# Graph attention in groups of 1024 nodes, each group's ending done inside the loop of the next

### What does this kernel compute?

```python
# L0: An = d[:, None] * (adj + I) * d[None, :]
h = relu(An @ (x @ W1) + b1)
x1 = layernorm(x + An @ (h @ W2) + b2)
# L1, on x1:
x_norm = ln(x1, g1, b1)
mask = (adj > 0) | eye(n)
for i in range(2):
    h = x_norm @ ff0_w[i].T
    s_src, s_dst = h @ attn_w[i, :c], h @ attn_w[i, c:]
    e = leaky_relu(s_src[:, None] + s_dst[None, :])
    atten = softmax(where(mask, e, NEG), axis=1)
    att = ln(atten @ h + x1, g2, b2)
    h_next = h_next + elu(att @ ff1_w[i].T) / 2
out = layernorm(x1 + h_next)
```

### What does the change do?

Groups have 1024 nodes (4 for each head) and chunks have 2 source blocks (16 in a group), so one ScalarE tile is 128x1024 and a VectorE mask instruction stays at 128x2048; two PSUM banks hold a group's sums and the groups alternate between two pairs. There is no `head_end`. What followed the sums of a group is cut into steps (`ending`), and each step stands after a fixed chunk of the one or two following groups, also where the following group is of the next head. The loop over both heads is one: the first 4 groups are written out, then a loop of `more * 2 + 1` turns of 4 groups each (one turn when no extra pass is wanted), and only the endings of the last groups stand after it.

Sums are copied as they are, and one multiplication of 128 rows by 128x257 (`mixed`) gives for each node the attention result, its product with the second weight (both kept in `A`), and the denominator, with nodes on the partitions. The residual's product with the second weight (`Z0`, `Z1`) is made beforehand, 16 turns of two multiplications of 128x256. The layer norm on the way is applied as a scale per node. The row of source terms is written to DRAM once and read back broadcast to 128 partitions for each group, where it was a multiplication into `srow`. The clearing of `ref`, `den` and `num` on GpSimd is gone.

```diff
-JC = 4
+WIDE = 1024
+JB = 2
...
+    G = N // WIDE
+    GB = WIDE // P
+    NC = B // JB
+    TS = 4
+    assert C == P and K == 2 and RING == BPG and NI > 3 and NG == 8 and G == 4 and NC == 16
...
+        W = sb("W", [P, 4, B, C], F32)
+        Z0, X1, Z1, ACC = range(4)
-        xnT_acc = sb("xnT_acc", [P, B, C], F32)
...
+        T = sb("T", [P, TS, JB, WIDE], F32)
+        mring = sb("mring", [P, TS, JB, WIDE], U8)
         Yw = sb("Yw", [P, B, C], F32)
-        srow = sb("srow", [P, K, N], F32)
-        Rrow = sb("Rrow", [P, N], F32)
-        ref = sb("ref", [P, N], F32)
-        den = sb("den", [P, N], F32)
-        num = sb("num", [P, N], F32)
-        T = sb("T", [P, TS, JC, GW], F32)
...
-            pool.memset(ref[:, :], 0.0).then_inc(sums_zeroed, 1)
-            pool.memset(den[:, :], 0.0).then_inc(sums_zeroed, 1)
-            pool.memset(num[:, :], 0.0).then_inc(sums_zeroed, 1)
...
+            act.dma_start(s_dram.rearrange("k (b p) -> (k b) p", p=P), s_rows[:, :]).then_inc(s_stored, 16)
...
+            def relus(q, g, c):
+                at = q * (G * NC) + (g * NC + c)
+                act.wait_ge(chunk_done, at_turn(at + 1))
+                if c == 0:
+                    act.wait_ge(row_ready, at_turn(q * G + (g + 1)))
+                for j in range(JB):
+                    last = act.activation(T[:, c % TS, j, :], Rrow[:, g % 2, :], ACT.Relu,
+                                          scale=ratio[:, c * JB + j:c * JB + j + 1], bias=small[:, 8:9])
+                last.then_inc(relu_made, 1)
...
+            def copy_sums(m, k):
+                act.wait_ge(chunk_done, at_turn(m * NC + (NC + TS)))
+                if not (isinstance(m, int) and m == 0):
+                    act.wait_ge(fold_done, at_turn(m * 2))
+                lo = (k % 2) * 2
+                act.activation(numS[:, :], ps[:, lo:lo + 2, :].rearrange("p a n -> p (a n)"), ACT.Copy).then_inc(num_copied, 1)
...
+            def square(m, h, part):
+                u = m * 2 + part
+                act.wait_ge(att_made, at_turn(u + 1))
+                act.sem_inc(act_gate, 1)
+                for i in range(part * BPG, (part + 1) * BPG):
+                    last = act.activation(squares[:, i, :], mix[:, i, bass.ds(1 - h, 1), :].rearrange("p o c -> p (o c)"),
+                                          ACT.Square, accum_out=sumsq[:, i:i + 1])
+                last.then_inc(squared, 1)
...
+            def scale_y(m, h, part):
+                u = m * 2 + part
+                act.wait_ge(rs_ready, at_turn(u + 1))
+                act.sem_inc(act_gate, 1)
+                for i in range(part * BPG, (part + 1) * BPG):
+                    last = act.activation(mix[:, i, bass.ds(1 - h, 1), :].rearrange("p o c -> p (o c)"),
+                                          mix[:, i, bass.ds(h, 1), :].rearrange("p o c -> p (o c)"),
+                                          ACT.Copy, scale=rs[:, i:i + 1])
+                last.then_inc(y_scaled, 1)
...
+            def exp_y(m, h, part):
+                u = m * 2 + part
+                act.wait_ge(y_ready, at_turn(u + 1))
+                act.sem_inc(act_gate, 1)
+                act.activation(mixed_half(part, h), mixed_half(part, 1 - h), ACT.Exp, scale=float(K)).then_inc(exp_y_ready, 1)
...
+            def ending(s, m, h, k, finish):
+                if s == 4:
+                    copy_sums(m, k)
+                if s in (11, 15):
+                    square(m, h, (s - 11) // 4)
+                if s in (12, 16):
+                    scale_y(m, h, (s - 12) // 4)
+                if s in (14, 18):
+                    exp_y(m, h, (s - 14) // 4)
+                if s in (25, 26) and finish:
+                    final_rows(m - 2, k, ACC - 3 * h, s - 25)
...
+            more = more_passes(act)
+            with act.Fori(0, more * 2 + 1) as turn:
+                q = Count(turn, 1, 1)
+                turn_weights(q)
+                for g in range(G):
                     for c in range(NC):
...
+                        relus(q, g, c)
+                        if c == 8:
+                            exp_factor(q, g)
+                        if c == 13:
+                            exp_row(q * G + (g + 1), (g + 1) % 2)
+                        for back in (2, 1):
+                            h = (turn >= more) if g >= back else (turn > more)
+                            ending(c + PHASE * (back - 1), q * G + (g - back), h, (g - back) % G, True)
+            last_phase = Count(more, 2 * G, 2 * G - 1)
+            for s in range(2 * PHASE):
+                if s < PHASE:
+                    ending(s + PHASE, last_phase - 1, 1, G - 2, True)
+                ending(s, last_phase, 1, G - 1, True)
...
+            def take_sums(m, k, part, first_pass):
+                u = m * 2 + part
+                v.wait_ge(fold_done, at_turn(u + 1))
+                blocks = blocks_of(k, part)
+                if first_pass:
+                    v.tensor_copy(A[:, blocks, :], ps[:, 4:4 + BPG, 0:2 * C + 1]).then_inc(fold_read, 1)
+                else:
+                    if part == 0:
+                        v.wait_ge(factor_ready, at_turn(m - (G - 2)))
+                        v.wait_ge(kept, at_turn(m - (G - 2)))
+                    for i, b in enumerate(range(k * GB + part * BPG, k * GB + (part + 1) * BPG)):
+                        last = v.scalar_tensor_tensor(out=A[:, b, :], in0=ps[:, 4 + i, 0:2 * C + 1], scalar=factor[:, b:b + 1],
+                                                      in1=A[:, b, :], op0=ALU.mult, op1=ALU.add)
+                    last.then_inc(fold_read, 1)
+
+            def mix_rows(m, h, k, part):
+                u = m * 2 + part
+                v.wait_ge(fold_read, at_turn(u + 1))
+                v.reciprocal(inv[:, half_of(part)], A[:, blocks_of(k, part), 2 * C]).then_inc(inv_ready, 1)
+                v.wait_ge(inv_ready, at_turn(u + 1))
+                v.sem_inc(dve_gate, 1)
+                for i in range(part * BPG, (part + 1) * BPG):
+                    b = k * GB + i
+                    last = v.scalar_tensor_tensor(out=mix[:, i, :, :], in0=A[:, b, 0:2 * C].rearrange("p (o c) -> p o c", o=2),
+                                                  scalar=inv[:, i:i + 1], in1=W[:, bass.ds(h, 2), b, :],
+                                                  op0=ALU.mult, op1=ALU.add)
+                last.then_inc(att_made, 1)
+
+            def add_bias(m, h, part):
+                u = m * 2 + part
+                v.wait_ge(y_scaled, at_turn(u + 1))
...
+            def elu(m, h, k, part, stage):
+                u = m * 2 + part
+                e = mixed_half(part, h)
+                if stage == 0:
+                    v.wait_ge(exp_y_ready, at_turn(u + 1))
+                    v.sem_inc(dve_gate, 1)
+                    v.tensor_scalar(e, e, 1.0, 1.0 / K, ALU.min, ALU.mult).then_inc(elu_low, 1)
+                elif stage == 1:
+                    v.wait_ge(elu_low, at_turn(u + 1))
+                    v.sem_inc(dve_gate, 1)
+                    v.scalar_tensor_tensor(out=e, in0=e, scalar=-1.0 / K, in1=mixed_half(part, 1 - h),
+                                           op0=ALU.add, op1=ALU.max).then_inc(elu_ready, 1)
+                else:
+                    v.wait_ge(elu_ready, at_turn(u + 1))
+                    v.sem_inc(dve_gate, 1)
+                    blocks = blocks_of(k, part)
+                    v.tensor_tensor(plane(ACC - 3 * h, blocks), plane(X1 + 2 * h, blocks), e, ALU.add).then_inc(sum_ready, 1)
+
+            def final_stats(m, h, k, part):
+                f = m - 2
...
+            def ending(s, m, h, k, first_pass, finish):
+                if s in (7, 11):
+                    take_sums(m, k, (s - 7) // 4, first_pass)
+                if s in (8, 12):
+                    mix_rows(m, h, k, (s - 8) // 4)
+                if s in (13, 17):
+                    add_bias(m, h, (s - 13) // 4)
+                for stage in range(3):
+                    if s in (15 + stage, 19 + stage):
+                        elu(m, h, k, (s - 15 - stage) // 4, stage)
+                if finish:
+                    if s in (20, 22):
+                        final_stats(m, h, k, (s - 20) // 2)
+                    if s == 23:
+                        final_moments(m - 2)
+                    if s == 24:
+                        final_shift(m - 2)
...
+            with v.Fori(0, more * 2 + 1) as turn:
+                q = Count(turn, 1, 1)
+                weigh_weights(q)
+                weigh(q, 0)
+                for g in range(G):
                     for c in range(NC):
...
+                        mask(q, g, c)
+                        if g == 0 and c + 1 < NC:
+                            weigh(q, c + 1)
+                        reference(q, turn >= more, turn == more, g, c)
+                        for back in (2, 1):
+                            h = (turn >= more) if g >= back else (turn > more)
```

(199 more changed lines are left out.)

789 lines of the change are left out of this document (362 added, 427 removed).

### What does the profiler show before the change?

The page is one execution under the profiler, slowest core; times in us unless marked ns, Lnnn a source line. Parts: engine busy times, 40 slices in busy tenths (PEclk is TensorE's granted clock), DMA queues, the critical chain, the costliest instruction groups (busy, mean ns, idle before and its releaser), DMA issues.

```text
span 1148.1 us, 10859 instructions
## 1 busy us (share of the span) xinstructions
PE 1024.3 (89%) x2807; PEld 495.8 (43%) x2809; DVE 765.7 (67%) x1400; ACT 590.3 (51%) x921; POOL 135.0 (12%) x165
## 2 busy tenths in 40 slices
PE   5588899999999999998499999999549999999953
PEld 5233344445544444445244444444434444444452
DVE  0467666552643444446699888886679988888677
ACT  3533332211100000015599888884469988888548
POOL 3011111110000000007300000000350000000027
PEclk9799999999999999997699999999878999999986
DMA  8899999995469999940122222221002222222002
GB/s 311 351 427 426 428 425 425 422 419 226 172 267 357 368 387 376 384 175 1 46 69 88 73 73 73 73 77 51 1 1 64 83 74 75 77 76 73 27 1 73
DMA packets 96029, 217.99 MB, mean 190 GB/s; under 512 B 5120, under 2 KB 80384, under 8 KB 86016
## 3 DMA queue, kind: packets, MB, share of 16 engines
q1 hardware_dynamic: 85056, 198.13, 45.6%
q10 hardware_dynamic: 10944, 19.54, 4.5%
HBM read 198.77 MB, written 18.87 MB: 190 GB/s over the span
## 4 chain that ended last, share of the span: by engine, by line
PE 71%; DMA 10%; DVE 8%; ACT 6%; issue 2%; ACTq 2%; POOL 0%; DVEq 0%
PE ps L904 70%; DMA rowbuf<-in_adj 10%; ACT rowbuf L403 2%; DVE T L816 1%; DVE Yw L740 1%; DVE inside L795 1%; DVE bn L678 1%; ACT Yw L495 1%; ACT xnT_acc L502 1%; ACTq L398 1%; DVE Yw L806 1%; ACTq L381 1%; DVE T L757 0%; PE ps L1027 0%; DVE mv L685 0%
## 5 line engine op out<-in xcount | busy, mean ns | idle before, releaser
L904 PE MATMUL ps<-T,Yw 128*128 128x512 f32 x1024 | 448.2, 598 | 32.0 <-DVE T L816 31.7
L904 PE MATMUL ps<-colbuf,stat 128*128 128x512 f32 x992 | 438.8, 598 | 27.7 <-DVE diag L626 27.1
L530 ACT ACTIVATE T<-Rrow,small,ratio 128x512 f32 (+1 forms) x512 | 374.4, 806 | 46.7 <-PE ps L904 46.5
L816 DVE SCALAR_TENSOR_TENSOR T<-T,mring 128x2048 f32<-128x2048 f32 x128 | 292.8, 2290 | 49.3 <-ACT T L530 47.4
L904 PEld LDWEIGHTS ps<-T,Yw 128*128 128x128 f32 x1024 | 195.7, 192 | 281.6 <-issue 245.2
L904 PEld LDWEIGHTS ps<-colbuf,stat 128*128 128x128 f32 x992 | 186.2, 191 | 249.4 <-issue 218.7
L403 ACT ACTIVATE rowbuf<-rowbuf 128x4096 f32<-128x4096 f32 (+30 forms) x32 | 66.2, 2068 | 144.6 <-DMA rowbuf<-in_adj 136.2
L421 ACT ACTIVATE stat<-xw_g 128x128 f32 (+1 forms) x32 | 10.0, 311 | 197.8 <-PE ps L904 181.5
L651 DVE TENSOR_SCALAR mtile<-colbuf 128x4096 uint8<-128x4096 f32 x30 | 68.8, 2293 | 10.8 <-DMA mask<-mtile 8.9
L647 DVE TENSOR_TENSOR colbuf<-colbuf,ident 128x128 f32 (+1 forms) x26 | 7.6, 292 | 90.8 <-DMA colbuf<-in_adjT 90.7
L334 POOL TENSOR_SCALAR rstd<-mv 128x4 f32<-128x4 f32 x24 | 5.5, 229 | 530.5 <-DVE mv L685 522.6
(11 more groups left out here) (138 smaller groups left out, 794.0 us busy)
## 6 DMA issues: line engine op xcount, KB each, us to landing
colbuf<-in_adjT SPq DMA_DIRECT2D x58, 2048.0 KB, 12.0
mring<-mask SPq DMA_DIRECT2D x128, 256.0 KB, 2.9
mask<-mtile ACTq DMA_DIRECT2D x32, 512.0 KB, 10.1
rowbuf<-in_adj SPq DMA_DIRECT2D x2, 2048.0 KB, 12.0
rowbuf<-in_adjT SPq DMA_DIRECT2D x2, 2048.0 KB, 13.2
x<-in_x ACTq DMA_DIRECT2D x8, 256.0 KB, 6.0
out<-xnT_acc SPq DMA_DIRECT2D x8, 256.0 KB, 2.3
rowbuf<-in_adj SPq DMA_DIRECT2D x1, 1984.0 KB, 7.6
```

What stands on the lines that cost most here:

```text
L530: last = act.activation(T[:, c % TS, j, :], row_of(Rrow, g), ACT.Relu, scale=ratio[:, c * JC + j:c * JC + j + 1], bias=small[:, 8:9])
L816: v.scalar_tensor_tensor(out=tile, in0=tile, scalar=1.0, in1=mring[:, c % TS, :, :].rearrange("p b n -> p (b n)"), op0=ALU.add, op1=ALU.mu ...
L904: return pe.matmul(*args, skip_group_check=True, **kw)
```

### How long did it take before?

| | us |
|---|---|
| median of 3 | 1149.23 |
| lowest, highest | 1146.41, 1152.11 |
| profiled execution, its own time | 1149.95 |
| its span in the profile | 1148.1 |
| PE busy | 1024.3 (89%) |
| DVE busy | 765.7 (67%) |
| ACT busy | 590.3 (51%) |
| POOL busy | 135.0 (12%) |
| granted TensorE clock, mean | 0.955 |

### What was predicted before the run?

The prediction took TensorE at full clock to set the pace inside the main loops. Its terms, -63 - 29 - 9 + 20 + 12 = -69 us, led from 1149 to 1080 us, between 1055 and 1110.

### Did it help?

The edit saved 6.4% of the run time.

The kernel now takes 1074.73 us (median of 4 runs, 1074.31 to 1075.51) against 1148.82 before: the ratio is 0.9362, with a 95% interval of 0.9344 to 0.9379. The profiled execution has a span of 1073.0 us against 1148.1, so 75.1 us went.

What follows compares the result with a forecast made beforehand.

Steps and rivals of the forecast that it cites:

- The gap between the heads, forecast -63: Between the two heads' loops: the 63 us without attention products vanish whole, -63 us.
- The end, forecast -29: Behind the last loop: only the last group's ending and a store remain, 28 us where 57 stood, -29 us.
- some fifteen: Behind the last loop: the number of dependent short steps on 1024 nodes in the remaining chain, put with a store at 28 us.
- The start, forecast -9: Ahead of head 0: slow DVE instructions beside GpSimd's clearing go, against Z products and the source row's DRAM trip, -9 us.
- More work for TensorE, forecast +20: In the loop: folds +27 us, half of the Z products +7, 16 denominator products gone -14; sum +20.
- stalls, forecast +12: In the tight loop: DVE passes TensorE in one group and masks are held back elsewhere, +12 us.
- in-order waits will hold back masks elsewhere: In loop groups other than the one where DVE passes TensorE: masks are delayed, part of the +12 us.
- a forecast 1.26: ScalarE's relus in the loop: some 1.26 us each when twice as wide, against 0.73 before, 40 us in a group.

### Why the prediction held, and where its terms were off

The forecast was 1080 us, from 1055 to 1110; the kernel takes 1074.7, against 1148.8 before. The direction and the mechanism held. Three terms of the sum were mis-sized, and their errors partly cancelled, which was luck: the end and the start brought 9.5 us less than forecast, and TensorE's added work and stalls together cost 16.2 us less.

**The main cause.** The time fell because the endings (fold, layer norm, second weight, ELU, sums) run on VectorE, ScalarE and GpSimd while TensorE multiplies for the next group. Before, no attention product ran for 62.4 us between the heads and for 56.8 us at the end; after, for 0 and 34.2. With all endings put behind the loops again, and the wide tiles and the new form of the sums kept, the kernel took 1184.5 us, slower than before the change by 36; with the engines packed as tightly as VectorE's busy time allows it would be an estimated 1147 us. So the wide tiles and the new form of the sums gain nothing without the overlap. They do make the room for it. With no ending in it, head 0's loop kept VectorE busy for 158.9 us and ScalarE for 158.2, where the kernel before had 198.2 and 193.2 in 229 us. So the old loop left VectorE 31 us for an ending that took it some 34, and the new one leaves 72 us for 42. By this estimate the old form would have left no margin for the overlap; no run has the overlap with the old form of the sums. With only the overlap from head 0 into head 1 undone the kernel took 1097.4 us. The step across the heads is thus worth 22.7 us, and doing the other groups' endings inside their own head's loop is worth the rest: 1184.5 - 1097.4 = 87 us as it was run, 50 against the estimate.

**The gap between the heads, forecast -63.** It measured -62.4. TensorE is busy for all 118 us from 737 to 855, across the boundary of the heads, at a granted clock of 1.00. Some 8 us of the old gap came with GpSimd's clearing of buffers: with one of its two clearings moved away the gap was 59.0 us, and behind the other the chain stood still for 4.8 us while GpSimd idled.

**The end, forecast -29 (28 us left of 57).** Mis-sized: 34.2 us are left, -22.6. The longest waits of the stretch from 1038 to 1073 us are hand-overs between engines (engine, line, what it waited for: us in total, times, longest):

```profile
POOL fin_scale L448 <- DVE fin_mv L1001: 16.0, 2, 8.2
ACT final L619 <- DVE fin_shift L1006: 11.4, 2, 7.1
POOL rs L440 <- ACT squares L593: 10.9, 2, 6.6
```

Every engine waits for another: VectorE is busy 15.2 of 34 us there, and ScalarE 13.4. The chain that ends last has more than twenty steps, not the forecast's "some fifteen": it runs through the last layer norm of the group before (ScalarE, to 1047.4) and then through both halves of the last group, one behind the other. 11.8% of it, 4 us, is time between steps. The order of the steps, made for the loop, costs some more. VectorE had the second half's attention results (`mix`) at 1049.7, but ScalarE squares them only behind the first half's exponential, from 1053.06:

```profile
1052.53 0.63 ACT L611 ACTIVATE mix<-mix 128x512 f32<-128x512 f32 x1 [0.97 <-DVE mix L969]
1053.06 0.29 ACT L593 ACTIVATE squares<-mix 128x128 f32<-128x128 f32 x1
```

How the 6 us divide among the missed steps, the hand-overs and the order was not tested.

**The start, forecast -9.** Mis-sized: -5.9. That the clearing held VectorE up was right. VectorE's 32-element instruction (`below`) took 0.23 us after, for 7.91 before, when GpSimd cleared three buffers beside it; in the kernel before with GpSimd's clearing moved it took 0.25. The second such instruction ran at the same time as the first, so it added nothing. `below` also began 7.1 us sooner, at 548.33 for 555.40. But the new order on ScalarE took much of both back. ScalarE's timeline of the kernel after:

```profile
546.29 0.27 ACT L537 ACTIVATE s_rows<-ps 64x128 f32<-64x128 f32 x1 [3.74 <-PE ps L1244]
...
555.73 0.60 ACT L545 ACTIVATE W<-ps 128x512 f32<-128x512 f32 x1 [0.27 <-PE ps L1110]
556.22 0.44 ACT L553 ACTIVATE mixed<-ps 128x128 f32<-128x128 f32 x2
556.68 1.28 ACT L559 ACT_TABLE_LOAD   x1
557.98 0.23 ACT L559 ACTIVATE ratio<-below 128x32 f32<-128x32 f32 x1
```

VectorE had `below` at 548.6 and the capped source row at 553.7, but the exponentials stand behind eight reads of the Z products in ScalarE's order, which go at the pace of TensorE's products, and came at 558.0. The source row's trip through DRAM cost nothing beyond that: it was in and capped 4 us before it was used.

**More work for TensorE, forecast +20, and stalls, forecast +12.** Together they measured +15.8, so the second was the wrong step: "in-order waits will hold back masks elsewhere". In head 1's four groups TensorE was busy 236.0 of 236 us.

The +15.8 can be worked out as an estimate without any stall. Only 56 of the 64 folds stand in the loop (+24), half of the Z products do (+7), and 14 denominator products are gone from the loops (-12). The clock gives back about 3: head 1's loop before began at a granted clock of 0.50, and its first 48 records took 23.6 us, where 53 records across the boundary of the heads take 22.9 us after. This adds up to +16.

The forecast had added VectorE's work in the first group of head 1 to 66 us (37 of masks, 18 of ending, 11 of weights) against TensorE's 58, from the mean length of one instruction. The trace has it busy 57.2 of 59 us: neighbours overlap, so four of 128x256 with a mean of 0.481 us take 1.67. That the four slots of T take up an ending step between two masks is likely, but no run with fewer slots shows it. That the margin is thin was shown on ScalarE's side. With each 128x1024 relu split into two of 128x512 the kernel took 1091.9 us, 17.1 more, with ScalarE busy 58 of 62 us in a group.

The wide relus cost less than forecast: 301.3/256 = 1.18 us each for a forecast 1.26. The Trainium skill, "ScalarE: Activation LUTs", section "What ACT_TABLE_LOAD costs", gives 0.833 ns for an element of a partition; by this figure, as an estimate, 512 more cost 427 ns. The trace agrees, with 1230 ns for 128x1024 against 806 for 128x512.

### What carries over to other kernels?

Cut the end of a stage into steps and hang them behind fixed chunks of the next stage's loop, if the engines that do them have room there; first add up busy time in one turn of the loop for each engine, not count times mean length. What makes the room may be a change that looks idle by itself. The wide tiles were worth 17 us here with the endings in ScalarE's order; in the kernel before, where TensorE was busy 228 of 229 us in a loop and ScalarE 193, they would likely have been worth nothing, which was not run. What remains behind the last loop is priced by its chain of steps in each engine's order, hand-overs included, not by busy time.

### What did the runs show of the hardware?

A VectorE instruction on 32 elements waited 7.9 us through GpSimd clearings that ran back to back, the third of which started 4.3 us after the VectorE instruction did; a one-element instruction of the same kind passed in 0.15 us during the first clearing. Behind a clearing of 128x4096, GpSimd's next instruction began late, though its input was ready within 0.4 us of the clearing's end: 7.16 us after it in the kernel before (at 816.55 us), 7.51 us after it in the kernel with the clearing moved (at 521.99 us). The profile names no cause for it.

Moving head 0's clearings 49 us ahead, and head 1's behind its last weights, won only 4.2 us in all: GpSimd's next work began 8.0 us later there, at 521.99 for 513.96.
